# A four-layer graph network: attention terms from a weight-times-vector product, fp32r weight products, and edge-filter tiles placed elsewhere

## What was changed

- **Attention terms.** Before, layer 1's node terms were h @ W.T, times the attention vectors on VectorE, reduced per head. Now TensorE multiplies the weights by the attention vectors (`Wa`, 512 x 16) after layer 0, and the node terms are h @ Wa. The products h @ W.T follow inside the first logits chunk.
- **fp32r passes.** The products h @ W.T of layers 0 and 1, and the product with the adjacency matrix, run in fp32r as high*high + high*low + low*high (the adjacency as exact, times high and low). GpSimd makes the high and low parts of weights and of h; VectorE those of `hW`. Layer 0's product is spread between the counts of edges.
- **Edge types as bytes.** The types ride with the indices as bytes and are broadcast once, in place of an int32 load per chunk.
- **One-hots.** The target one-hots of layer 1 are made chunk by chunk, in place of two blocks of 8192 edges.
- **Filter tiles.** 32 tiles, not 40, lie in layer 1's logits and digits (12 and 20, before 22 and 18). Eight lie between layer 1's last scatter and layer 2's first gather. The 24 in layer 2's loop stay.

```diff
-KP = 10
-FILTER_A = (0, 2, 5, 8, 11, 14, 17, 20, 22)
-FILTER_R = (22, 24, 26, 28, 30, 32, 34, 37, 40)
+KP = 8
+KT = 10
+FILTER_A = (0, 2, 3, 4, 6, 7, 8, 10, 12)
+FILTER_R = (12, 15, 17, 20, 22, 25, 27, 30, 32)
...
         def filter_bank(t):
-            return bank(3 + t % 2) if t < KP * G else bank(6)
+            if t < KP * G:
+                return bank(3 + t % 2)
+            return bank(5 + t % 2) if t < KT * G else bank(6)
 
         def filter_stage(t):
 
             if t < KP * G:
                 return WN[:, t % 4], f"filter_out{t % 4}", t // 4
             n = t - KP * G
-            return u(2304 + n % 2 * C, C), f"filter_late{n % 2}", n // 2
+            return late[n % 4], f"filter_late{n % 4}", n // 4
 
         def loop_tile(t):
 
...
-            sp.wait_ge(sem("l0_hW_ps"), 1)
             if layers > 1:
+                load(sp, LW[:, 0:KC], d["L1_W"], "L1_Wn")
+                load(sp, V[:, 1], row(d["L1_gamma"]), "l1_affine")
+                load(sp, V[:, 2], row(d["L1_beta"]), "l1_affine")
+                sp.wait_ge(sem("l0_split"), 3)
                 load(sp, WN[:], d["L1_WT"], "L1_W")
-            if layers > 1:
-
-                sp.wait_ge(sem("x_done"), 1)
-                def types(i, b, wait):
-                    c = i * 2 + b
-                    if wait:
-                        sp.wait_ge(sem("l1a_onehots"), c - 1)
-                    sp.dma_start(typ[:, b], d["type_rows"][:, bass.ds(c * CE, CE)]).then_inc(sem(f"in_type{b}"), 16)
-                types(0, 0, False)
-                types(0, 1, False)
+                sp.wait_ge(sem("f_split"), 2)
                 rbf(0)
                 rbf(1)
-                sp.wait_ge(sem("l1_esd"), 1)
-                load(sp, V[:, 1], row(d["L1_gamma"]), "l1_affine")
-                load(sp, V[:, 2], row(d["L1_beta"]), "l1_affine")
+                sp.wait_ge(sem("x_done"), 1)
+                load(sp, typ, rows8[2].partition_broadcast(HD), "types")
                 rbf(2)
                 rbf(3)
                 for c in range(NCH):
...
+            pool_chain = Chain(pool, "pool_chain")
+
+            def split(hi, lo, src, name):
+
+                pool_chain(pool.tensor_copy(hi, src))
+                pool.tensor_tensor(lo, src, f(hi), ALU.subtract).then_inc(sem(name), 1)
+            pool.wait_ge(sem("in_L0_W"), 16)
+            split(W0s[0][:, 0:2], W0s[1][:, 0:2], WN[:, 0:2], "l0_split")
+            pool.wait_ge(sem("turned"), 2 * TURNS.index("n0") + 2)
+            split(hT0s[0], hT0s[1], hT, "l0_split")
+            split(W0s[0][:, 2:4], W0s[1][:, 2:4], WN[:, 2:4], "l0_split")
+            if layers > 1:
+                pool.wait_ge(sem("l0_count"), 1)
+                pool.wait_ge(sem("in_L1_W"), 16)
+                for k in range(0, KC, 2):
+                    split(W1s[0][:, k:k + 2], W1s[1][:, k:k + 2], WN[:, k:k + 2], "l1_split")
 
...
+                pool.wait_ge(sem("f_split"), 2)
+                pool.wait_ge(sem("l0_ps"), 1)
+                pool.memset(T8, 0.0).then_inc(sem("l1_t8"), 1)
+                filter_low(0)
+                pool.wait_ge(sem("turned"), 2 * TURNS.index("n1") + 2)
+                split(hT1s[0], hT1s[1], hT, "l1_split")
+                for g in range(1, KP):
                     filter_low(g)
...
                 for g in range(NG):
-                    both_ends(g, g % 2, g >= 2)
+                    targets(g, g % 2, g >= 2)
+                    if g == 0:
+                        for late_g in range(KP, KT):
+                            filter_low(late_g)
+                    columns(g, g % 2, g >= 2)
                     if g == 1:
-                        filter_low(KP)
-                    elif g % 2 == 0 and g and KP + g // 2 < NG:
-                        filter_low(KP + g // 2)
+                        filter_low(KT)
...
+                act.wait_ge(sem("l1_wa_ps"), 1)
+                act.activation(Wa.rearrange("p a b -> p (a b)"), bank(2)[:, 64:128], ACT.Copy).then_inc(sem("l1_wa"), 1)
                 norm("n1")
+                act.preload_act_table_set("softplus")
+                act.wait_ge(sem("in_l2_weights"), 80)
+                filter_soft(0)
                 transposed("n1", 3, hT)
...
+                for g in range(KP, KT):
+                    filter_soft(g)
+                act.preload_act_table_set("natural_log_exp_and_others")
                 norm("n1o")
+                for t in range(KP * G, KP * G + G):
+                    filter_evict(t)
             if layers > 2:
                 norm("n2")
                 act.preload_act_table_set("softplus")
+                for t in range(KP * G + G, KT * G):
+                    filter_evict(t)
                 for k in range(NH):
                     act.wait_ge(sem("turned_ps"), 2 * TURNS.index("n2") + k + 1)
...
-            pe.wait_ge(sem("turned"), 2 * TURNS.index("n0") + 2)
-            pe.wait_ge(sem("in_L0_W"), 16)
-            node_mm(5, hT, WN).then_inc(sem("l0_hW_ps"), 1)
-
-
-            for t in range(T // 2):
-                if t % (2 * G) == 0:
-                    pe.wait_ge(sem("l0_onehots"), t // (2 * G) + 1)
-                if t % G == 0:
-                    pe.wait_ge(sem("l0_sources"), t // G + 1)
-                for k in range(2):
-                    for h in range(NH):
-                        m = pe.matmul(bank(h)[:, 0:N], EN16[:, t + k * (T // 2), h * P:(h + 1) * P], SN16[k][:, t],
-                                      start=t + k == 0, stop=t + k == T // 2)
+            def node_mm3(o, h, xs, ws, k0, k1, start, stop):
+
+                for k in range(k0, k1):
+                    for a, b in ((0, 0), (0, 1), (1, 0)):
+                        m = pe.matmul(o, xs[a][:, k, h * P:(h + 1) * P], ws[b][:, k],
+                                      start=start and k == k0 and a + b == 0, stop=stop and k == k1 - 1 and a == 1)
+                return m
+
+            def hW_part(h, k0):
+
+                pe.wait_ge(sem("l0_split"), 2 if k0 == 0 else 3)
+                return node_mm3(bank(5 + h), h, hT0s, W0s, k0, k0 + 2, k0 == 0, k0 == 2)
+
+            for i in range(T // 2 // G):
+                pe.wait_ge(sem("l0_onehots"), i + 1)
+                if i < T // 2 // G - 1:
+                    pe.wait_ge(sem("l0_sources"), i + 1)
+                for t in range(i * G, i * G + G):
+                    for k in range(2):
+                        for h in range(NH):
+                            m = pe.matmul(bank(h)[:, 0:N], EN16[:, t + k * (T // 2), h * P:(h + 1) * P],
+                                          SN16[k][:, t], start=t + k == 0, stop=t + k == T // 2)
+                if i == 3:
+                    hW_part(0, 0)
+                if i == 4:
+                    hW_part(1, 0)
+                if i == 5:
+                    hW_part(0, 2)
             m.then_inc(sem("l0_count"), 1)
+            hW_part(1, 2).then_inc(sem("l0_hW_ps"), 1)
             pe.wait_ge(sem("l0_adj"), 1)
+            pe.wait_ge(sem("fills"), 1)
             for h in range(NH):
                 for k in range(NH):
-                    m = pe.matmul(bank(2)[:, h:h + 1], adjT[:, k, h * P:(h + 1) * P], one_col[:, 0:1],
+                    m = pe.matmul(bank(2)[:, 2 * h:2 * h + 2], adjT[:, k, h * P:(h + 1) * P], ones[:, 0:2],
                                   start=k == 0, stop=k == NH - 1)
             m.then_inc(sem("l0_deg"), 1)
-            pe.wait_ge(sem("l0_hW"), 1)
-            for h in range(NH):
-                for k in range(NH):
-                    m = pe.matmul(bank(h), adjT[:, k, h * P:(h + 1) * P], hW[:, k, :], start=k == 0, stop=k == NH - 1)
+            for part in range(2):
+                pe.wait_ge(sem("l0_hW"), part + 1)
+                for h in range(NH):
+                    for k in range(NH):
+                        m = pe.matmul(bank(h), adjT[:, k, h * P:(h + 1) * P], hWs[part][:, k, :],
+                                      start=part + k == 0, stop=part + k == NH)
             m.then_inc(sem("l0_ps"), 1)
+            if layers > 1:
+                pe.wait_ge(sem("in_L1_Wn"), 16)
+                pe.wait_ge(sem("l1_a"), 1)
...
+                pe.wait_ge(sem("in_l2_weights"), 80)
+                filter_hidden(0)
                 transpose_nodes("n1", Hn, 3)
                 pe.wait_ge(sem("turned"), 2 * TURNS.index("n1") + 2)
-                pe.wait_ge(sem("in_L1_W"), 16)
-                node_mm(5, hT, WN).then_inc(sem("l1_h_ps"), 1)
-                pe.wait_ge(sem("in_l2_weights"), 80)
-                filter_hidden(0)
+                pe.wait_ge(sem("l1_wa"), 1)
+                for h in range(NH):
+                    for k in range(KC):
+                        m = pe.matmul(bank(2)[:, 128 + h * 2 * HD:128 + (h + 1) * 2 * HD], hT[:, k, h * P:(h + 1) * P],
+                                      Wa[:, k], start=k == 0, stop=k == KC - 1)
+                m.then_inc(sem("l1_es_ps"), 1)
...
+                        pe.wait_ge(sem("l1_split"), 3)
```

(205 more changed lines are left out.)

33 lines of the change are left out of this document (11 added, 22 removed).

## The program it belongs to

```python
h = relu(layernorm(x))                       # before every layer
# layer 0
adj[src, dst] = 1, adj[i, i] = 1; deg = adj.sum(1)
x = x + (rsqrt(deg) * adj * rsqrt(deg)) @ (h @ W.T + b)
# layer 1
hw = (h @ W.T).reshape(n, 8, 64)
e = leaky_relu(einsum(hw[src], a_src) + einsum(hw[dst], a_dst), 0.2)
e = e * (1 + et_emb[edge_type]) * edge_weight
p = exp(e - segment_max(e, dst))             # floor 0 in the max
out = segment_sum(hw[src] * p / segment_sum(p, dst), dst) + h
x = x + layernorm(out) * gamma + beta
# layer 2: the filters depend on the edges only, not on x
f = (softplus(f_ij @ Wf1 + bf1) - log 2) @ Wf2 + bf2, times edge_weight
x = x + ...segment_sum(products of h[dst] @ W_in, unit vectors and f, by src)...
# layer 3: edge network, two hidden layers with mish
```

## Baseline

| | before |
|---|---|
| median of 3 runs | 1036.74 us (1033.84 to 1036.87) |
| the profiled execution's own time | 1036.52 us |
| its span | 1034.7 us |
| TensorE matmul busy | 926.5 us (90%) |
| VectorE busy | 665.7 us (64%) |
| ScalarE busy | 448.6 us (43%) |
| GpSimd busy | 214.3 us (21%) |
| chain that ended last | TensorE 77%, VectorE 20%, ScalarE 1% |

### One profiled run, no edit

One profiled execution on the slowest core, in us unless ns is written; L12 is line 12 of the kernel. 1 busy time (PEld: TensorE's weight loads), 2 busy tenths in 40 slices (PEclk: granted clock), 3 DMA queues, 4 the chain that ended last, 5 costly groups with the idle time before them and its releaser, 6 DMA issues.

```text
span 1034.7 us, 13635 instructions
## 1 busy us (share of the span) xinstructions
PE 926.5 (90%) x5072; PEld 718.7 (69%) x5072; DVE 665.7 (64%) x1424; ACT 448.6 (43%) x795; POOL 214.3 (21%) x157
## 2 busy tenths in 40 slices
PE   5649799899995799999999679999999999999995
PEld 3426588688884576767766538888888888888862
DVE  8674778367777688888899656544555454554434
ACT  6325432244542577676666314333333333333321
POOL 1001100234355165675555000000000000000000
PEclk9878887799998899999999989999999999999998
DMA  7003311400000233333333020000000000030000
GB/s 238 17 20 131 120 67 65 154 1 1 1 1 1 83 108 110 104 112 101 113 92 112 1 82 21 11 11 11 11 21 11 11 11 10 11 133 1 1 1 20
DMA packets 26455, 55.04 MB, mean 53 GB/s; under 512 B 4094, under 2 KB 4626, under 8 KB 25366
## 3 DMA queue, kind: packets, MB, share of 16 engines
q1 hardware_dynamic: 26390, 54.18, 16.0%
HBM read 36.85 MB, written 17.32 MB: 52 GB/s over the span
## 4 chain that ended last, share of the span: by engine, by line
PE 77%; DVE 20%; ACT 1%; issue 1%; DMA 0%; POOL 0%; DVEq 0%; SPq 0%
PE PS L752 13%; PE PS L753 13%; PE PS L1038 11%; PE PS L1054 6%; PE PS L1053 6%; PE PS L1055 6%; DVE MSG L1481 4%; PE PS L746 3%; PE PS L857 2%; PE PS L801 2%; DVE U L1473 2%; PE PS L788 1%; PE PS L1041 1%; PE PS L1040 1%; PE PS L802 1%; PE PS L803 1%
## 5 line engine op out<-in xcount | busy, mean ns | idle before, releaser
L752 PE MATMUL PS<-MSG,EN 128*128 128x512 f32 x512 | 205.0, 400 | 18.7 <-DVE MSG L1481 18.2
L753 PE MATMUL PS<-MSG,EN 128*128 128x512 f32 x512 | 200.3, 391 | 0.0
L752 PEld LDWEIGHTS PS<-MSG,EN 128*128 128x128 f32 x512 | 96.2, 188 | 54.7 <-DVE MSG L1481 33.9
L753 PEld LDWEIGHTS PS<-MSG,EN 128*128 128x128 f32 x512 | 96.4, 188 | 19.3 <-issue 0.2
L707 ACT ACTIVATE MSG<-U 128x512 fp32r<-128x512 f32 x64 | 40.5, 632 | 157.1 <-DVE U L1586 157.1
L1581 DVE TENSOR_TENSOR HT<-U,HT 128x512 fp32r<-128x512 f32 x64 | 44.3, 692 | 97.7 <-ACT U L710 97.7
L1053 PE MATMUL PS<-W2S,HT 128*128 128x512 f32 x256 | 99.6, 389 | 0.0
L1054 PE MATMUL PS<-W2S,HT 128*128 128x512 f32 x256 | 99.6, 389 | 0.0
L1055 PE MATMUL PS<-W2S,HT 128*128 128x512 f32 x256 | 99.6, 389 | 0.0
L1581 DVE TENSOR_TENSOR MSG<-U,MSG 128x512 fp32r<-128x512 f32 x64 | 44.3, 693 | 82.5 <-ACT U L710 82.5
L491 POOL TENSOR_SCALAR EN<-node_row,src_col 128x256 fp32r<-128x256 f32 x64 | 79.9, 1263 | 80.1 <-PE PS L753 80.1
(11 more groups left out here) (282 smaller groups left out, 1893.4 us busy)
## 6 DMA issues: line engine op xcount, KB each, us to landing
WN<-l_filter_w SPq DMA_DIRECT2D x64, 256.0 KB, 2.6
l_filter_w<-WN SPq DMA_DIRECT2D x40, 256.0 KB, 2.0
l_filter_w<-U SPq DMA_DIRECT2D x24, 256.0 KB, 2.0
L<-in_ea64T SPq DMA_DIRECT2D x32, 128.0 KB, 2.7
WN<-in_L_WT SPq DMA_DIRECT2D x2, 1024.0 KB, 5.5
LW<-in_L_W1ab SPq DMA_DIRECT2D x1, 2048.0 KB, 7.8
WN<-in_L_W SPq DMA_DIRECT2D x2, 1024.0 KB, 5.2
LW<-in_L_W SPq DMA_DIRECT2D x1, 2048.0 KB, 10.1
```

The costliest lines, as they stand in the source:

```text
L752: pe.matmul(o, lhsT, hi, start=start, stop=False, skip_group_check=skip)
L753: return pe.matmul(o, lhsT, lo, start=False, stop=stop, skip_group_check=skip)
```

## On the chip

Change in run time: +0.76%.

The changed kernel took 1043.10 us (median of 4 runs, 1042.19 to 1044.65), the kernel before in the same runs 1035.43 us (median of 4, 1033.84 to 1036.87). The ratio is 1.0076, with a 95% interval of 1.0064 to 1.0088: slower by about 8 us, where 1018.5 us, some 17 us less, had been forecast. The spans of the two profiled executions differ as much (1042.5 and 1034.7 us).

What follows compares the result with a forecast made beforehand. TensorE was taken to bound the logits chunks after the first, VectorE, ScalarE and short products the path before. Terms -5.5 - 16 - 3.5 + 3 + 4 = -18 us gave 1018.5 us, range 1011 to 1027.

Steps and rivals of the forecast that it cites:

- Layer 0 was to be 5.5 us shorter: Up to layer 1's h: 4.88 us of target one-hots leave the path, h ready about 5.5 us sooner.
- slower case: First 200 us: GpSimd, slowed beside one-hots, delays split products some 15 us, TensorE's clock falls: 1041 us; chance of slower 0.02.
- The attention terms were to save 16 us: From layer 1's h to first logits product: about 6 us of new work replaces the old, saving 16 us.
- The logits were to be 3.5 us shorter: Layer 1's logits: ten filter tiles leave TensorE, 24 fp32r products come in, gaining 3 to 4 us.
- The digits were to be 3 us longer: Layer 1's digits: two more filter tiles and the low half of the table cost about 3 us.
- The gap between the layers was to be 4 us longer: Layer 1 to 2: softplus groups and table load delay the root 2 us, evictions and tiles the transposes 2 more.

## Afterwards

### Why the prediction was wrong

**The main cause.** The change gave GpSimd twelve passes of 1024 columns (six copies at 1.03 to 1.20 us and six subtractions at 2.3 to 2.7 us) to split weights and h into high and low parts. VectorE's bf16 one-hots and its passes with two SBUF inputs that fall beside them last until about the end of the GpSimd pass. The kernel before with just the six passes of layer 0 added, whose results nothing reads, took 1043.19 us in place of 1035.19 us. The changed kernel without all twelve took 1029.43 us in place of 1043.10 us, and the constant weights that it has instead delay it by about 1.9 us. So the splits cost an estimated 14 to 16 us, more than the whole loss of 8 us; without them, and with that work left undone, the rest of the change gains about 6 us.

The page "SBUF — State Buffer" of the Trainium skill (section "Who interferes with whom") says of VectorE and GpSimd that "only the shared port pair causes contention, and it's an exclusive lock". In the section "SBUF: two separate sides" it adds that the lock is held for the whole instruction, against VectorE passes in a two-port mode or with two SBUF inputs. The traces agree: a bf16 one-hot of 0.28 us lasted up to 2.36 us beside a 2.40 us subtraction, and a Newton product with two SBUF inputs (a step of the reciprocal square root, on 128x2 values) 1.84 us in place of 0.16 us, while passes that read PSUM kept their length (0.68 us each, at 50.6 and 51.5 us).

**Layer 0 was to be 5.5 us shorter; it was 15.5 us longer.** This is the step that failed. The forecast took 4.88 us of target one-hots off the path, added the spread-out product of h and the weights, and put the new GpSimd passes at nothing: it let VectorE's one-hots run at their old pace. It looked at the wrong side: its slower case had GpSimd slowed beside the one-hots, with the split products some 15 us late, for 1041 us, and a slower kernel got 2 chances in 100. The nearness of that 1041 us to the measured 1043.10 us is luck: in layer 0 GpSimd kept its pace and VectorE lost it. Of the 15.5 us, 10.3 us stand before the first adjacency pass (47.14 us against 36.86), 2.0 us between it and the first pass that updates x, and 3.2 us from there to h. Leaving the splits out brings h of layer 1 forward by 11.4 us (59.21 against 70.64), and by 13.3 us if the 1.9 us are added that the fills in that kernel cost: about 7.5 us before the first adjacency pass and 5.8 us behind it. What is left is still no gain: 59.21 less 1.9 is 57.3, against 55.15 before. In that kernel the product in pieces between the counts isn't free, since TensorE waits for ScalarE's one-hots first (3.4 us) and then does both; the first adjacency pass starts at 41.50 - 1.9 = 39.6 us against 36.86. The stretch from there to the first pass that updates x does shrink without the splits, from 12.5 to 8.7 us, as forecast. Then the product of weights and attention vectors (6.8 us on TensorE, 32 instructions) stands ahead of the reciprocal square root of layer 1's normalisation on ScalarE: 9.0 us from x to the last pass of h, against 5.8 us. The prediction had no term for it. With the root put first the kernel took 1041.88 us, only 1.2 us less, since TensorE itself is then the last.

**The attention terms were to save 16 us; they saved 13.9 us.** A 9.35 us product and VectorE's multiplications and reductions were to give way to a 16-column product and a set of one-hots of 3.3 us, 6 us in all. From h to the first logits product it is 9.1 us in place of 23.1. The mechanism was right, the new part was priced too low. Without the splits the stretch is still 8.4 us, and its path is not through the one-hots: VectorE's last pass of h (0.7 us), transposes (2.0), a copy (0.7), the 16-column product (3.6) and small passes over its result (1.4). With the splits the one-hots end last: the two source one-hots took 3.2 us in place of 1.4, beside a low part of the filters and then the split of h, and the type one-hots 2.8 us in place of 0.7 beside the split of h.

**The logits were to be 3.5 us shorter; they were 4.6 us shorter.** Right: ten filter tiles leave, and 24 products come in that take 7.2 us together.

**The digits were to be 3 us longer; they were 3.6 us longer.** Right in size. Of the two reasons given, two more tiles and a low half of the table, the second doesn't show: with the tiles put back, 18 in the digits as before the change, they took 85.2 us, against 85.9 us before, though at a granted clock of 0.86 in place of 0.80. How the 3.6 us divide between tiles and clock no run shows.

**The gap between the layers was to be 4 us longer; it was 5.4 us longer.** Right in mechanism: the two softplus groups and a table load of 1.28 us hold the root back by 2 us, and the last two tiles, which wait for evictions behind ScalarE's second table load, hold the transposes back by another 4.4 us, of which 1.1 us come back behind them. The term was short by 1.4 us. Those two tiles ran at 0.43 us a product, the lower clock; at the 0.24 us of the tiles before them, eight products would take 1.5 us less, by estimate. With the tiles put back into the logits and digits the kernel took 1043.88 us, so this move as a whole neither cost nor gained.

**Unforecast:** 0.8 us in layer 1's message loop and 1.1 us in layer 2's, for which no run looked for a cause. With nothing but the root moved, layer 2's loop took 234.3 us, as before the change, so its 1.1 us may be no more than what executions differ by.

### What to carry to other kernels

Work moved to an idle GpSimd is not free when VectorE is on the path. Price it by what VectorE does at that moment: here bf16 one-hots and passes with two SBUF inputs that met a GpSimd pass lost up to its whole length, however small they were (0.28 us became up to 2.36 us, 0.16 us became 1.84 us). Put such GpSimd passes where VectorE reads PSUM or waits, and look in the trace for VectorE instructions whose length grew with nothing of them changed.

An instruction that is removed from the path gives what it measured only if no other engine is close behind: without the splits, ScalarE's one-hots and TensorE's pieces took over in layer 0 at once.

### What the runs showed of the hardware that was not expected

- A 128x2 product of VectorE took 1.84 us in place of 0.16 us beside a GpSimd subtraction of 1024 columns.
- GpSimd's fills do it as well: beside a fill of 2048 columns a 128x128 compare on VectorE took 1.90 us, where the same pass in the groups of the kernel before took 0.285 us.
- In layer 0 GpSimd did not slow down: its 1024-column subtraction took 2.39 us under the one-hots, and 2.35 us where VectorE was idle, in the kernel with the root first. Elsewhere the loss was on the other side as well. In the logits of the changed kernel a 512-column subtraction, 1.27 us otherwise, took 3.56 us beside VectorE's one-hots of 1024 columns, of which the first two kept their length and the next two took 2.42 us in place of 1.40 us (timelines of GpSimd and of VectorE):

```profile
98.67 3.56 POOL L485 TENSOR_TENSOR EN<-TAB,EN 128x512 fp32r<-128x512 f32 x1 [5.80 <-ACT EN L604]
```

```profile
99.05 0.73 DVE L1358 TENSOR_SCALAR MSG<-dst_row,node_col 128x1024 bf16<-128x1024 uint8 x1
99.71 0.73 DVE L1358 TENSOR_SCALAR LW<-dst_row,node_col 128x1024 bf16<-128x1024 uint8 x1
100.37 2.42 DVE L1362 TENSOR_SCALAR ST<-src_row,node_col 128x1024 bf16<-128x1024 uint8 x2
```

- With ten filter tiles fewer, TensorE's granted clock in the logits was 0.83 in place of 0.95, which gave back part of what the removed tiles freed: the filters' products of 512 columns in the logits and digits took about 460 ns in the mean in place of 428 ns.
